# Products with V in runs of four, one per 32-row slice, in a causal attention stage

**Trace summary.** The page is one execution under the profiler, slowest core; times in us unless marked ns, Lnnn a source line. Parts: engine busy times, 40 slices in busy tenths (PEclk is TensorE's granted clock), DMA queues, the critical chain, the costliest instruction groups (busy, mean ns, idle before and its releaser), DMA issues. The chain is left out here.

```text
span 3588.0 us, 60037 instructions
## 1 busy us (share of the span) xinstructions
PE 3140.3 (88%) x17316; PEld 1476.1 (41%) x17316; DVE 1817.7 (51%) x5709; ACT 1621.5 (45%) x3676; POOL 105.9 (3%) x110
## 2 busy tenths in 40 slices
PE   7486788997769999999989989989989999988999
PEld 4254455665423333333333333333333333325776
DVE  6364662223646555555655555555555555642222
ACT  3253453232345455455545545545555554542332
POOL 3100000000300000000000000000000000000000
PEclk9787888998979899999989999999999998998999
DMA  6868854112655555655555555555556555534100
GB/s 189 155 104 110 105 88 121 37 40 75 185 178 172 167 161 157 175 156 159 169 162 160 166 169 167 169 155 173 164 163 175 163 155 172 166 106 120 48 23 18
DMA packets 521169, 493.19 MB, mean 137 GB/s; under 512 B 131348, under 2 KB 513736, under 8 KB 520904
## 3 DMA queue, kind: packets, MB, share of 16 engines
q1 hardware_dynamic: 520904, 490.41, 52.0%
HBM read 269.98 MB, written 220.21 MB: 137 GB/s over the span
## 5 line engine op out<-in xcount | busy, mean ns | idle before, releaser
L1778 PE MATMUL ca_ps_o<-ca_pt,ca_vh 128*17 128x512 f32 (+3 forms) x2560 | 826.6, 552 | 45.5 <-DVE ca_ot L1355 37.1
L1534 DVE TENSOR_REDUCE ca_top<-ca_ps_s 128x1 f32<-128x512 f32 (+3 forms) x896 | 519.4, 588 | 300.7 <-PE ca_ps_s L1711 293.0
L1653 ACT ACTIVATE ca_pt<-ca_ps_f 128x512 f32<-128x512 f32 (+3 forms) x896 | 456.6, 524 | 245.3 <-PE ca_ps_f L1747 237.9
L1711 PE MATMUL ca_ps_s<-ca_ks,ca_qs 96*128 96x512 bf16 (+3 forms) x1408 | 468.0, 360 | 11.7 <-DVE ca_top L1534 9.4
L1624 ACT ACTIVATE ca_r_sb<-ca_ps_rw 128x256 f32<-128x256 f32 x512 | 196.6, 384 | 453.3 <-PE ca_ps_rw L1693 328.0
L1747 PE MATMUL ca_ps_f<-ca_qs,ca_ks 99*128 99x512 bf16 (+3 forms) x896 | 316.0, 359 | 18.4 <-ACT ca_pt L1653 18.4
L1549 DVE CUSTOM_DVE_ANT_0 ca_p<-ca_ps_s,ca_bias 128x384 f32<-128x384 f32 (+2 forms) x512 | 271.0, 529 | 83.1 <-issue 82.5
L1667 ACT ACTIVATE ca_p<-ca_p,ca_negtop 128x384 f32<-128x384 f32 (+2 forms) x512 | 304.2, 594 | 10.1 <-DVE ca_negtop L1554 10.1
L1624 ACT ACTIVATE ca_pt<-ca_ps_p 128x384 f32<-128x384 f32 x256 | 127.3, 497 | 394.3 <-PE ca_ps_p L1726 394.3
L1711 PEld LDWEIGHTS ca_ps_s<-ca_ks,ca_qs 96*128 96x128 bf16 x1408 | 135.3, 102 | 378.5 <-issue 333.9
L1726 PE MATMUL ca_ps_p<-ca_ident,ca_p 128*128 128x128 f32 x1440 | 270.3, 295 | 9.6 <-ACT ca_qs L1624 8.3
(11 more groups left out here) (208 smaller groups left out, 3882.0 us busy)
## 6 DMA issues: line engine op xcount, KB each, us to landing
prob_rows<-ca_p SPq DMA_DIRECT2D x512, 192.0 KB, 2.8
ca_bias<-bias_rows SPq DMA_DIRECT2D x448, 192.0 KB, 2.7
bias_rows<-ca_r_sb SPq DMA_DIRECT2D x512, 128.0 KB, 1.8
ca_w<-prob_rows SPq DMA_DIRECT2D x512, 128.0 KB, 3.0
wa_ks<-qk_a SPq DMA_DIRECT2D x48, 288.0 KB, 17.8
qk_a<-pa_parts SPq DMA_DIRECT2D x32, 384.0 KB, 2.6
wa_qs<-qk_a SPq DMA_DIRECT2D x48, 256.0 KB, 16.4
qk_b<-pb_parts SPq DMA_DIRECT2D x32, 384.0 KB, 2.7
```

The costliest lines, as they stand in the source:

```text
L1534: nc.vector.tensor_reduce(top[:, m % 2, c:c + 1], ps_s[:, bank, 0:far[c][1]], AX.X, ALU.max)\
L1653: nc.scalar.activation(pt[:, PT_AT[g % GPH] + b, q0:GROUP], ps_f[:, bank, q0:GROUP], ACT.Exp)\
L1711: nc.tensor.matmul(ps_s[:, bank, 0:keys], qs[0:STACK, k, i * P:(i + 1) * P], ks[0:STACK, k, k0:k0 + keys], start=True, stop=True).then_inc ...
L1778: done = nc.tensor.matmul(ps_o[ct * CT:ct * CT + DV, q0:GROUP], left, right[:, q0:GROUP], start=n < tiles, stop=n >= len(parts) - tiles, s ...
```

**Old kernel.**

| what | before |
|---|---|
| median of 3 runs | 3596.7 us |
| lowest and highest run | 3589.33 and 3617.4 us |
| span of the profiled execution (its own time is one of the runs above; it is not marked which) | 3588.0 us |
| busy PE / DVE / ACT, share of the span | 88% / 51% / 45% |
| mean granted TensorE clock (1 is 2.4 GHz) | 0.916 |
| causal stage, from 1100 to 3100 us: records of products with `pev_d` (16 a head) | 464, so 29 heads, 69.0 us each |
| products with V and `pev_d` in that window, busy (sum of their shapes) | 970.9 us, 33.5 us a head |

**Computes.**

```python
scores = jnp.einsum('bhqd,bhkd->bhqk', Q, K) / SCALE
rel_k = pek[idx]                       # idx: distance clipped to [-256, 256]
scores = scores + jnp.einsum('bhqd,qkd->bhqk', Q, rel_k) / SCALE
scores = jnp.where(causal[None, None], scores, -jnp.inf)
attn = jax.nn.softmax(scores, axis=-1)
out = jnp.einsum('bhqk,bhkd->bhqd', attn, V)
rel_v = pev[idx]
out = out + jnp.einsum('bhqk,qkd->bhqd', attn, rel_v)
```

**Patch.** Three things differ. Products that were spread between the score chunks and far blocks of a step now all come at the end of the step. They are dealt to the four steps in fours (4, 0, 4, 2 for the group of ten; 4, 4, 4, 2 for fourteen; 4, 4, 4, 6 for eighteen), instead of in quarters. And within a group (but for the first of a head) the three key blocks nearest the diagonal come first.

```diff
@@ -1205,6 +1205,11 @@
         return items[len(items) * s // 4:len(items) * (s + 1) // 4]
 
 
+    def fours(items, s, gi):
+
+        at = (0, 4, 4, 8) if gi == 1 else (0, 4, 8, 12)
+        return items[at[s]:at[s + 1] if s < 3 else len(items)]
+
     S_BANKS, F_BANKS = 3, 2
     score_at, far_at, S_USES, F_USES = {}, {}, [0] * S_BANKS, [0] * F_BANKS
     for m in range(UNITS):
@@ -1754,7 +1759,7 @@
                 near = [(pev_d[:, c, :], wt[:, gi, c, :], 0, None) for c in range(2)]
                 if gi == 0:
                     return [v_of(0), near[0], near[1], v_of(3), v_of(1), v_of(2)]
-                return [v_of(b) for b in range(4 * gi + 4)] + near
+                return [v_of(b) for b in (*range(4 * gi + 1, 4 * gi + 4), *range(4 * gi + 1))] + near
 
             def weigh(t, g, part, n, valid):
 
@@ -1806,20 +1811,18 @@
                     if g is not None:
                         places = list(range(len(weigh_parts(g))))
                         if g % GPH:
-                            weighs += [(g, part, x) for x in quarter(places, part)]
+                            weighs += [(g, part, x) for x in fours(places, part, g % GPH)]
                         elif part == 3:
                             weighs += [(g, part, x) for x in places]
                 m = n - LAGS["turn"]
                 first_weighs = [what for what in weighs if what[1] == 0]
                 weighs = [what for what in weighs if what[1] > 0]
-                steps_here = max(1, len(scores), len(fars), len(weighs))
+                steps_here = max(1, len(scores), len(fars))
                 for c in range(steps_here):
                     if c < len(scores):
                         score_chunk(t, n, c)
                     if c < len(fars):
                         far_block(t, *fars[c])
-                    if c < len(weighs):
-                        weigh(t, *weighs[c], valid)
                     if c == (steps_here - 1) * SHARED_AT // 4:
                         g = group_at(n, "spread", valid)
                         if g is not None:
@@ -1830,7 +1833,7 @@
                 if valid(m):
                     turn_near(t, m, n, valid)
 
-                for what in first_weighs:
+                for what in weighs + first_weighs:
                     weigh(t, *what, valid)
 
             emit(pe, steps)
```

**Forecast.** TensorE was taken to bound the causal stage, busy 91.4 of 100 us. From 3597 us, 460 came off for rounds, 65 was added for waits and 45 for the clock: 3247, predicted as 3245, range 3140 to 3390.

**Effect.** Faster: a run takes 8.5% less time than it did.

The changed kernel takes 3290.6 us (median of 4 runs, 3285.0 to 3292.4) against 3597.6 us for the kernel before (3589.33 to 3617.4): a ratio of 0.915, with a 95% interval of 0.9114 to 0.9185. That is 307 us less.

What follows compares the result with a forecast made beforehand.

Steps and rivals of the forecast that it cites:

- The mechanism: Causal stage: four products back to back into different 32-row slices take 0.98 us, one alone between other matmuls 0.96.
- the sum: Whole kernel: 3597 - 460 + 65 + 45 = 3247 us.
- The count of rounds: TensorE, causal stage: about 29 rounds a head become 14; 15 of 0.96 us leave, 460 us over 32 heads.
- The wait that was expected to grow: TensorE waiting for VectorE's output copy, 37.1 us in 29 heads, should grow; VectorE's 42 us a head nears about 57.
- the idle term: TensorE meets score and far banks sooner and waits for ScalarE and VectorE: 2 us a head allowed, 65 us.
- a granted clock of 0.90 for 0.95: TensorE: more idle time lowers the clock on 48 us of work, 1 to 2 us a head, 45 us.
- The rival: Causal stage: idle gaps drop TensorE to mean clock 0.6, 76 us a head, about 3820 us; slower by over 1%: 0.02.

**Why the prediction was right.**

It named 3245 us with a range of 3140 to 3390, and the time is 3290.6 us. The mechanism is as forecast; that the sum comes so near is in part luck, because two of its terms missed in opposite ways (below).

**The gain comes from products that run side by side, and that is shown.** TensorE was busy with the products of the probabilities with V for 32.1 us of a head's 69.0 before, and for 15.1 of 59.6 after. The prediction had read that four V products in a run cost as much as one alone, if they write different 32-row slices of the output bank: 0.98 against 0.96 us. In the changed kernel a run of four takes 0.98 us at the full clock. With the runs in the same places, but all four products of a run in one slice, a run took 3.54 us, the products were busy 35.0 us a head in place of 15.1, and the kernel took 3733.9 us, 14% more than the changed kernel (1.0412/0.915) and 4% more than the one before. The Trainium skill (TensorEngine Tiling (Array Packing), Tiling Modes) says that different tiles can work in parallel, and that there are four of them at 32 columns. The same page of the Trainium skill (Overview) gives up to 4 as the speedup in theory; the trace agrees, with 3.54/0.98 = 3.6. The Trainium skill (TensorE: Matmul & The Clock Gate, Part 3: Packing small matmuls — row/col tiling) lists 2.38 for three column tiles, the only packing by columns alone that it times; four of 17 columns in f32 do better here.

**Which part of the change does it.** Gathering the products at the end of a step, with their order and dealing as before, gave 3323.4 us (ratio 0.9273), 86% of the gain. The dealing in fours with near blocks first gave the other 1.2%, and only on top of the gathering: with the products left spread between score chunks and far blocks it made the kernel 1.7% slower (3648.3 us).

**The count of rounds.** The prediction counted 29 rounds a head before and 14 after (a round is the time of one product, or of up to four side by side), at 0.96 us each, 14.4 us less. It set a lower clock against that, 1.4 us a head, so it expected 13.0 us less of TensorE's busy time. That fell from 63.1 to 49.0 us, 14.1 less. So this part of the sum was about 1 us a head too careful. The products alone fell by 17.0 us (32.1 to 15.1), and the rest of the work took 2.9 us more. Three things account for that, the first and the last as estimates. In the trace a product's record runs 0.07 us into the next instruction (1.03 us long, 0.96 to the next start), and there are about 15 such ends fewer in a head, 1.0 us. The clock is some 1.2 us (below). And the single product had a guest that the prediction did not see: four transposes of VectorE's maxima (`ca_neg_parts`, 3 columns each) stood behind a product in two of the four groups of a head, and ran inside its time. Before, and then after, where they stand alone:

```profile
1989.95 0.60 PE L1778 MATMUL ca_ps_o<-ca_pt,ca_vh 128*17 128x512 f32 x1
1989.96 0.39 PE L1736 MATMUL ca_ps_p<-ca_ident_b,ca_neg_parts 128*3 128x128 bf16 x4
1990.39 0.59 PE L1778 MATMUL ca_ps_o<-ca_pt,ca_vh 128*17 128x512 f32 x1
1990.92 0.28 PE L1747 MATMUL ca_ps_f<-ca_qs,ca_ks 99*128 99x256 bf16 x1
```

```profile
1976.62 0.39 PE L1741 MATMUL ca_ps_p<-ca_ident_b,ca_neg_parts 128*3 128x128 bf16 x4
1976.94 0.34 PE L1716 MATMUL ca_ps_s<-ca_ks,ca_qs 96*128 96x384 bf16 x1
```

The product with them takes 0.97 us to the next start, as without them; alone they take 0.32, so the change gave back about 0.6 us a head.

**The new waits, where the term was too small.** The prediction allowed 2 us a head, 65 us, for TensorE meeting its score and far banks sooner. The bank waits did grow by about that: from 0.87 to 2.67 us a head. But idle time grew by 4.8 us a head, some 155 us. Left out were the load of the next head's queries (0.72 to 1.88 us), VectorE's sum of the output, which frees the bank that TensorE transposes into (0 to 1.14), VectorE's copy of the spread maxima (0 to 0.44) and the load of `ca_w`, the probabilities of the near keys that are read back from memory (1.47 to 1.82). The wait that was expected to grow, for VectorE's copy of the output, did not: 1.28 and 1.21. The forecast had VectorE at 42 us a head, from one stretch of 100 us; over the whole steady part it is 39.6 before and 38.7 after. So the idle term was 90 us too small, the busy time fell by 38 us more than the sum had it, and 9 us more were gained outside the steady part's 9.3 us a head: 90 - 38 - 9 = 43 us, the miss against the 3247 of the sum.

**Why those waits are there.** The single products, slow as they were, had stood where VectorE and ScalarE needed time. With the runs of a group's second to fourth step issued whole in the middle of the step, not at its end, products stay side by side and the kernel took 3211.1 us (ratio 0.8948 to the kernel before, the changed one 0.915): TensorE idle 8.9 in place of 10.7 us a head, with less waiting for score and far banks, for the output's sum and for the maxima. So about 72 us of the change's cost lies in the place of the run. Its length matters little for these waits: with runs of 3.54 us in the same places, the score and far banks were waited for 3.24 us a head, against 2.67 with runs of 0.98 us. The Trainium skill (TensorEngine Tiling (Array Packing), Performance Considerations) warns that after such a speedup the emptying of PSUM may become the limit. The trace agrees in part: VectorE and ScalarE have 38.7 and 35.3 us of work in a head of 59.6 and are not full, yet all these waits are for them to empty a bank. The waits for loads at the change of heads are a separate thing: taking away the one for queries, by asking for them a step later, moved it onto the load of `ca_w` (3.70 and 3.53 us a head for both) and changed the time by nothing that can be measured (ratio 0.9128 against 0.915). What would shorten the two together was not tried.

**The clock.** The prediction took a granted clock of 0.90 for 0.95, 45 us. The window's clock went from 0.93 to 0.90, and the kernel's from 0.916 to 0.900. What it is worth can be read from the kernel with one slice for a run: there the window has a clock of 0.99, and TensorE's other work takes 30.3 us a head in place of 33.9. A third of that, for 0.03 of clock, is an estimate of 1.2 us a head, 38 us, so the term had about the right size. The rival, a clock at its lower level for most of the stage and about 3820 us, did not come: the clock over the window stayed at 0.90. Its price was also worked out too low. It set 76 us of work against the 69.0 us of a whole head, idle time included; with the 8 us of idle time that the forecast itself has, it comes to some 4070 us.

**What to carry to other kernels.**

Small matmuls that write different 32-row slices of a bank cost here what one costs, for up to four (0.98 and 0.96 us), but only if they stand next to each other in TensorE's program; count rounds of neighbours, not products, and gather before balancing. Look also for what ran beside a lone product before: it must be paid for once the product is gone. Then see where the gathered run stands: what it no longer separates will wait on the engines that empty the banks, and placing the whole run in the middle of that work kept the gain and brought another 2%. Before removing a wait for one load, look at the next load behind it.

**What the runs showed of the hardware.**

One product between other matmuls cost 0.96 us, and four in a row in the same slice 3.54 us, so each of the three further ones added 0.86 us. As an estimate from these two, going from other matmuls to a product and back costs 0.10 us. The Trainium skill (TensorEngine Tiling (Array Packing), Tiling Modes) says that a change of tiling mode drains TensorE; the 0.10 us would fit that, and no run here takes such a drain apart from other causes.

What runs side by side need not be of one kind: four bf16 transposes of 3 columns took no time of their own beside one f32 product of 17 columns (0.97 us for both, 0.96 for the product alone), and 0.32 us between full-width matmuls.

The granted clock can fall after a long wait and stay low though TensorE is then busy. Stretches of the changed kernel around a change of heads (length, busy PE, PEld, DVE, ACT, POOL, clock, DMA share, GB/s):

```profile
1986.00:1991.00 5.00, 3.73 (x25) 1.99 (x23) 3.74 (x15) 3.34 (x9) 0.00 (x0) 1.00 0.82 201
1991.00:1995.50 4.50, 0.35 (x2) 0.10 (x1) 0.34 (x3) 0.99 (x2) 0.00 (x0) 0.87 0.36 132
1995.50:2002.80 7.30, 7.06 (x24) 3.96 (x24) 4.42 (x14) 3.50 (x8) 0.00 (x0) 0.50 0.65 187
2002.80:2004.50 1.70, 1.70 (x7) 0.32 (x9) 0.58 (x3) 0.99 (x2) 0.00 (x0) 0.50 0.66 239
2004.50:2012.00 7.50, 6.73 (x49) 3.09 (x43) 5.15 (x18) 4.51 (x12) 0.00 (x0) 0.99 0.75 197
```

After 4.5 us in which TensorE worked 0.35 us, 9 us ran at 0.50 of full speed, 1.2 GHz, before 0.99 came back. The many waits of 0.2 to 0.6 us are not followed by this: the stretch from 2004.5 holds two, and has 0.99. The kernel before has such a fall at the change of heads too, after 3.9 us with 1.77 us of work, and a shorter one:

```profile
2004.00:2007.90 3.90, 1.77 (x11) 0.76 (x11) 1.82 (x7) 1.97 (x5) 0.00 (x0) 0.80 0.46 152
2007.90:2013.00 5.10, 4.98 (x18) 2.92 (x18) 2.79 (x9) 2.38 (x6) 0.00 (x0) 0.50 0.59 185
```

So the waits at the change of heads seem to cost more than their own length, in both kernels; that they bring the fall is read from the order of events, and no run took it apart from the rest. In the kernel with one slice for a run, where TensorE waited for loads once in 23.25 heads (0.4 us), the clock was 0.99 over the window. A single long wait does not always bring the fall: there, after 2.79 us of waiting for the copy of the output, the clock stayed at 1.00 for the 15 us that followed, while after 2.86 us of the same wait in the changed kernel it was 0.50 from 2.1 us behind the wait on. What tells the two apart stays open.
